# A graph network on one core: another order of the 25 node tiles, and two ring sizes

## What was changed

The order of the tiles becomes 10 slots, then 41, 11, 12, 14, 15, 16, 17, 19, 21, 24, 22, 20, 19, 18, 18, 17, 17, 16, 15, 14, 14, 13, 13, 9. Before, it was 10, 12, 13, 14, 15, 16, 17, 17, 18, 19, 21, 24, 41, 22, 20, 19, 18, 17, 16, 15, 14, 14, 13, 11, 9. In the first pass the ring of attributes gets 51 places and the ring of records 68.

```diff
 CAPS = [41, 24, 22, 21, 20, 19, 19, 18, 18, 17, 17, 17, 16, 16, 15, 15, 14, 14, 14, 13, 13, 12, 11, 10, 9]
-RANKS = [*range(TILES - 2, 0, -2), *range(0, TILES, 2)]
+RANKS = [23, 0, 22, 21, 18, 15, 12, 9, 6, 3, 1, 2, 4, 5, 7, 8, 10, 11, 13, 14, 16, 17, 19, 20, 24]
 SLOTS = [CAPS[r] for r in RANKS]
...
-    ROOM, PROOM, RROOM = 67, 46, 88
+    ROOM, PROOM, RROOM = 67, 51, 68
     RT = 3
     at, need = ring([n + 1 for n in SLOTS], ROOM)
```

## What the kernel has to compute

```python
# layer 0, attention with 4 heads
alpha = leaky_relu(a_src[src] + a_dst[dst], 0.2)
alpha = exp(alpha - segment_max(alpha, dst)[dst]); alpha = alpha / (segment_sum(alpha, dst)[dst] + 1e-16)
out = batch_norm(segment_sum(h[src] * alpha, dst) + bias)
# layer 1
edge_agg = segment_sum(edge_attr_128 @ We + be, dst)
x_comb = concatenate([x, edge_agg]); h = x_comb + segment_sum(x_comb[src], dst)
out = relu(h @ W1 + b1) @ W2 + b2
# layer 2: two of these convolutions, then attention with 8 heads over k[src], v[src]
m = concatenate([x[dst], x[src], ea]) @ w1 + b1
m = silu(group_norm(m)) @ w2 + b2
out = segment_sum(m, dst) / clip(count, 1)
# layer 3
out = segment_sum((x @ W)[src] * (edge_attr_16 @ edge_w), dst) + b
```

## The kernel as it stood

| what | before |
|---|---|
| time, median of 3 runs | 3793.95 us (3790.48 to 3794.61) |
| the profiled execution, its time and its span | 3794.69 us, span 3793.1 us |
| GpSimd (POOL) busy | 2522.3 us, 66% |
| VectorE (DVE) busy | 2091.2 us, 55% |
| TensorE (PE) busy | 1824.7 us, 48% |
| ScalarE (ACT) busy | 589.9 us, 16% |
| GpSimd between two gathers ("issue"), all six passes | 772.8 us |
| GpSimd waits for records in the first pass (runs L712, on PE meta_T L983) | 3.9 us, once |
| GpSimd waits at the ends of passes (L103, and ACTq L1759) | 118.0, 51.6 and 41.6 us |
| GpSimd waits for the messages of the convolutions | 0.6 us |

### One profiled run, no edit

One profiled execution on the slowest core, in us unless ns is written; L12 is line 12 of the kernel. 1 busy time (PEld: TensorE's weight loads), 2 busy tenths in 40 slices (PEclk: granted clock), 3 DMA queues, 4 the chain that ended last, 5 costly groups with the idle time before them and its releaser, 6 DMA issues. The chain is left out here.

```text
span 3793.1 us, 24229 instructions
## 1 busy us (share of the span) xinstructions
PE 1824.7 (48%) x6762; PEld 1051.9 (28%) x6763; DVE 2091.2 (55%) x4245; ACT 589.9 (16%) x1506; POOL 2522.3 (66%) x2660
## 2 busy tenths in 40 slices
PE   0245524552110114776776775875442454554653
PEld 0223312332000002443553443543221232221221
DVE  6657736765321334775886775886664676111111
ACT  0112213222000001221332221321000001000000
POOL 0267756761777776777774777774777574777776
PEclk9856656665555556887887887886665666676776
DMA  3343334331223221223221223222335332223221
GB/s 98 116 112 106 104 56 119 110 92 47 56 56 54 55 56 47 56 55 52 55 57 39 58 59 52 59 60 63 107 104 107 85 108 60 53 53 50 55 53 44
DMA packets 137561, 268.18 MB, mean 71 GB/s; under 512 B 50792, under 2 KB 82691, under 8 KB 135242
## 3 DMA queue, kind: packets, MB, share of 16 engines
q0 software_dynamic: 96096, 235.86, 26.1%
q1 hardware_dynamic: 40362, 20.09, 2.0%
q10 hardware_dynamic: 960, 10.60, 0.7%
HBM read 243.41 MB, written 22.95 MB: 70 GB/s over the span
## 5 line engine op out<-in xcount | busy, mean ns | idle before, releaser
L1314 POOL DMA_INDIRECT rows<-convolution_rows,sources x850 | 815.3, 959 | 310.0 <-issue 257.8
L156 POOL DMA_INDIRECT rows<-second_rows,sources x425 | 401.1, 944 | 213.1 <-issue 129.2
L156 POOL DMA_INDIRECT rows<-attention_rows,sources x425 | 402.7, 948 | 187.0 <-issue 128.6
L156 POOL DMA_INDIRECT rows<-last_rows,sources x425 | 401.2, 944 | 170.8 <-issue 129.2
L740 POOL DMA_INDIRECT rows<-first_rows,source_rows x425 | 403.3, 949 | 156.8 <-issue 128.0
L1814 DVE TENSOR_TENSOR rows<-rows,edge_weights 128x1024 f32<-128x1024 f32 (+6 forms) x65 | 66.7, 1026 | 443.8 <-DMA rows<-last_rows,sources 439.3
L1340 PE MATMUL node<-one_over_count,messages 128*128 128x128 f32 x1700 | 275.4, 339 | 54.9 <-ACT messages L1398 54.9
L1327 PE MATMUL message<-conv_edge_w,meta_T 128*128 128x512 f32 (+3 forms) x468 | 260.0, 641 | 86.7 <-DVE messages L1467 79.9
L1174 DVE TENSOR_REDUCE acc<-rows 128x128 f32<-128x1792 f32 (+15 forms) x25 | 94.8, 3792 | 359.4 <-DMA rows<-second_rows,sources 359.4
L1340 PEld LDWEIGHTS node<-one_over_count,messages 128*128 128x128 f32 x1700 | 271.4, 254 | 75.8 <-ACT messages L1398 71.2
L1785 PE MATMUL edge_weights<-L_edge_w,meta_T 128*128 128x512 f32 (+3 forms) x234 | 164.4, 842 | 235.9 <-DVE rows L1814 232.9
(11 more groups left out here) (389 smaller groups left out, 3591.2 us busy)
## 6 DMA issues: line engine op xcount, KB each, us to landing
rows<-convolution_rows,sources POOLq DMA_INDIRECT x850, 2.5
rows<-first_rows,source_rows POOLq DMA_INDIRECT x425, 2.6
rows<-second_rows,sources POOLq DMA_INDIRECT x425, 2.5
rows<-attention_rows,sources POOLq DMA_INDIRECT x425, 2.8
rows<-last_rows,sources POOLq DMA_INDIRECT x425, 2.5
edge_records<-records ACTq DMA_DIRECT2D x1, 6240.0 KB, 16.2
convolution_rows<-new_rows SPq DMA_DIRECT2D x50, 64.0 KB, 1.6
attention_rows<-new_rows SPq DMA_DIRECT2D x25, 128.0 KB, 1.7
```

The costliest lines, as they stand in the source:

```text
L156: nc.gpsimd.indirect_dma_start(out=G[:, at[t] + f - OFF[t], 0:width], out_offset=None, in_=table, in_offset=bass.IndirectOffsetOnAxis(ap=K ...
L1314: nc.gpsimd.indirect_dma_start(out=G[:, uat[u] + k, :], out_offset=None, in_=K.tb[i], in_offset=bass.IndirectOffsetOnAxis(ap=K.idx[:, f0 + ...
```

## On the chip

Change in run time: +0.45%.

The changed kernel takes 3810.15 us (median of 5 runs, 3807.98 to 3811.83) against 3792.44 us for the kernel before (5 runs): ratio 1.0045, 95% interval 1.0032 to 1.0058, slower by 17.7 us. The profiled execution after has a span of 3810.3 us, 17.2 us more than that of before.

A forecast was written before the change was run, and what follows sets the result against it. GpSimd's one-by-one gather issue was taken to bound the kernel, so only its ring waits move. Attention pass +4 us (45.5 added, 41.6 removed), logit pass +3, convolutions 0, last but one tile +1 or 2: 3801 us, range 3785 to 3820.

The forecast's parts named there:

- GpSimd sets the pace, only its waits can move: All six passes: 425 gathers cost GpSimd about 531 us each pass in any order; only its waits for rings change.
- The three waits of the old order in the first pass: Attention pass, removed: stop ahead of the 41-slot tile 24.9 us, attributes after it 12.8, records 3.9; 41.6 together.
- The records of the fourth tile wait for the lookup of the tile of 41 slots, 15 us: Attention pass: with 68 places these records wrap onto the 41-slot tile, awaiting its lookup and transposition; wait 15 us.
- The later requests for records cost once 6.5 us: Attention pass: records needed one tile earlier than before make GpSimd wait once, about 6.5 us.
- the +4 that was forecast for it: Attention pass: 45.5 us of added waits against 41.6 us removed, so +4.
- The attributes behind the tile of 41 slots, 24 us, the rows at about the same time: Attention pass: attributes free 34 us after the last gather, 11 us of issues between, row ring ending there too; wait 24.
- Logit pass +3 us: Logit pass: only 11 issues (14 us) follow the large tile's last gather; wait taken as 24 us against 20.9, so +3.
- VectorE had come late from earlier tiles: Logit pass, old order: VectorE's lateness delayed the large tile's release; early in the pass this delay is gone.
- Convolutions 0: Convolution passes: they keep their 40-slot lead, so the change costs 0.
- Ends of the passes +1 or 2 us: Ends of passes: the last but one tile has 13 slots, not 11, costing +1 or 2 us.
- The other side of the forecast, 3782 us: Faster case: second tile's lookup hidden behind first gathers, logit-pass release in 33 us; 3782 us; chance of faster 0.2.

## Review

### Why the prediction was right in its direction and short in its size

Slower was forecast, 3801 us with a range of 3785 to 3820; the time is 3810.15 us. That is +17.7 us where +7 was forecast, and the direction had a chance of only 0.42, next to 0.38 for a time within 0.2% of the kernel before. The main cause is the ring of records, cut from 88 to 68 places: its waits in the first pass are 32.2 us in place of 3.9, and with 84 places in the same order the kernel took 3775.62 us, 34.5 us less than the changed one, with no such wait left and no other grown by more than 1 us.

- **GpSimd sets the pace, only its waits can move: right.** Its gathers are as many as before; its busy time is 2523.7 against 2522.3 us. The three waits of the old order in the first pass are gone, 41.6 us.
- **The records of the fourth tile wait for the lookup of the tile of 41 slots, 15 us: right.** 15.9 us. Six more places of the ring took this wait away alone, with the two later ones at 13.3 us, and the kernel took 3790.28 us, the time of the kernel before (ratio 0.9999, 0.9989 to 1.0009).
- **The later requests for records cost once 6.5 us: this step failed.** Two tiles, of 24 and 22 slots, overlap a tile two before in a ring of 68, and they waited 10.2 and 6.1 us. The term was counted for one tile, which leaves out 6.1 us. It was also sized from a row of the old trace in which the lookup had begun 3.2 us before GpSimd came to its request; in the changed kernel it began as GpSimd came there (440.07 and 440.0), so the wait was 10.2 us and not 6.5. How far the lookup runs behind differs from order to order: with the tile of 41 slots first, the same request waited 20.2 us. This one term, 16.2 in place of 6.5 us, is 9.7 us of the gap between the 15.0 us that the first pass lost and the +4 that was forecast for it.
- **The attributes behind the tile of 41 slots, 24 us, the rows at about the same time: right.** 22.8 us and 1.3 us. The rule behind it, the time of release after the last gather less the issues that lie between, held again with that tile first: 12 more issues lay between (10 gathers, one for attributes, one for records), 15.0 us, and the wait fell from 22.8 to 8.0 us.
- **Logit pass +3 us: the sum came out by luck, half of its reason was wrong.** The forecast was that the wait behind the large tile goes from 20.9 to 24 us; it went to 26.8, so +5.9. Another wait of 3.4 us, which the forecast did not count, fell to 0.3, and the two together make the +2.8 (24.3 to 27.1 us). The release moved from 48.4 to 40.6 us after the last gather, where 38 was taken, because TensorE went straight from the multiply to the products (6.6 us sooner). That VectorE had come late from earlier tiles was wrong: in both kernels it idled for the rows when it began the tile, 37.6 us before the change and 51.2 us after it.
- **Convolutions 0: right. Ends of the passes +1 or 2 us: not seen.** The messages of the convolutions held GpSimd for 0.6 us before and after; the ends of the passes changed by -1.5, +1.2 and -1.2 us, together -1.5.

The other side of the forecast, 3782 us, needed the lookup of the second tile hidden and a release in the logit pass after 33 us. Neither was the case: the lookup was in the open for 15.9 us, and the release came after 40.6. But the new order with its longer ring of attributes is the better one once the records are out of the way: it beats the kernel before by 0.4% (ratio 0.9960, 0.9946 to 0.9974). In the old order GpSimd waited 24.9 us ahead of the large tile and 12.8 us behind it, 37.7 us together; in the new one, with 84 places for the records, it waits 21.6 us behind it and not ahead of it.

### What to carry to other kernels

When several rings share a space, ask for each tile how many tiles back the ring makes its request wait, and compare that with how far ahead the request is made. A request made two tiles ahead that must wait for a tile two back waits for work that runs at that moment; here that cost 4 to 20 us each time, and 6 more places of 128 bytes in each partition took 15.9 us away. Count every tile for which this holds, not only the one beside the largest, and don't size the later ones from another stretch: how late the other engines run there is what sets the wait.

### What was not expected of the hardware

The attributes of the tile of 41 slots, two transfers of 24 and 17 slots issued one behind the other, took 12.6 and 14.1 us to land, where the median of all 26 such transfers is 5.7 us. The trace of their line, kernel after, from 280 to 300 us:

```profile
DMA to landing us min/median/max: 12.6/13.3/14.1
```

It isn't their size alone: in the kernel before, the same two took 12.2 and 13.6 us, but the attributes of the tile of 24 slots, as many bytes as the first of the two, landed in 6.9 us.

In the stretch from 290 to 304 us the DMA engines were busy to 94% and moved 176 GB/s. That mean hides two different stretches (view of windows, kernel after; columns: stretch, its length, busy us of PE, PEld, DVE, ACT and POOL, clock, DMA share, GB/s):

```profile
280.00:291.00 11.00, 0.00 (x0) 0.00 (x0) 0.00 (x0) 0.00 (x0) 8.45 (x9) 0.50 0.96 43
290.00:304.00 14.00, 0.00 (x0) 0.00 (x0) 0.00 (x0) 0.17 (x1) 10.65 (x12) 0.50 0.94 176
300.00:306.00 6.00, 0.00 (x0) 0.00 (x0) 0.00 (x0) 2.17 (x8) 4.65 (x5) 0.50 0.99 416
```

The engines show as busy to 96% already in the 11 us before the attributes are asked for (291.2), while they move only 43 GB/s of gathered rows; ten microseconds earlier, from 270 to 280, the same gathers moved 48 GB/s at a share of 39%. From 300 us on the bytes flow at 416 GB/s. So in the 9 us behind their request the attributes hardly moved (81 GB/s with the rows, 291 to 300 us), and then landed within 7 us. What fills the engines late in the large tile stays open. A high busy share of the DMA engines does not say here that many bytes move.

The Trainium skill (DMA: Bandwidth & Descriptors, section Anatomy of one DMA) fits the time of one transfer issued by GpSimd as 2.0 us plus its bytes over 436 GB/s. An estimate from it for both parts together, 41 slots of 512 bytes on 128 partitions, 2.7 MB, is 8.2 us; the trace shows 15.3 us from the first issue (291.2) to the last landing (292.4 + 14.1), and the measurement decides. The rate agrees with the stretch from 300 to 306 us; the waiting ahead of it is not in the sum.

So the large tile pays not only by its slots: its attributes land in more than twice the usual time, and the masks behind them hold up the weights. In the logit pass VectorE began the tile of 41 slots 10.1 us after the start of its last gather (2694.44 to 2704.55), though the median landing of that pass' gathers, where the profile has one, is 2.8 us; for the last gathers of this tile it has none. The same picture shows there: from 2690 to 2695 us the DMA engines were busy to 90% at 80 GB/s, against 37% at 105 GB/s from 2660 to 2670, and from 2703 to 2705 they moved 287 GB/s. The profile names the rows as what VectorE waited for; what held them stays open.
